# A layer's token scatter: first block in two halves, padding stored by SyncE, x loaded ahead of the waits for slots

**Trace summary.** How to read it: one execution, slowest core, us unless ns; L and a number is a source line. 1 busy time by engine, 2 the same in 40 slices (tenths; PEclk the granted TensorE clock), 3 DMA queues, 4 the chain that set the end, 5 groups by cost and what they waited for, 6 DMA issues and landing times.

```text
span 2014.7 us, 34416 instructions
## 1 busy us (share of the span) xinstructions
PE 1716.4 (85%) x10133; PEld 922.3 (46%) x10133; DVE 1487.5 (74%) x4709; ACT 1056.5 (52%) x2307; POOL 892.9 (44%) x886
## 2 busy tenths in 40 slices
PE   4342499999999998998999889989988998998888
PEld 3342266666666444444444444434444443443266
DVE  5556133333346799999989998899999899999756
ACT  1010133333342466776676676667667666766642
POOL 2776500000121266566556655665665556565200
PEclk9555699999999999999899999999999999999999
DMA  5776333332244343453454345344434534453389
GB/s 182 254 276 216 121 108 108 108 107 87 79 100 95 73 82 67 71 97 54 75 92 67 61 91 82 54 90 74 71 55 95 81 57 91 69 75 64 102 263 352
DMA packets 191739, 218.91 MB, mean 109 GB/s; under 512 B 60567, under 2 KB 154010, under 8 KB 189516
## 3 DMA queue, kind: packets, MB, share of 16 engines
q1 hardware_dynamic: 178892, 182.68, 40.7%
q0 software_dynamic: 12672, 34.10, 5.1%
HBM read 95.70 MB, written 76.69 MB: 86 GB/s over the span
## 4 chain that ended last, share of the span: by engine, by line
PE 57%; DVE 17%; ACT 8%; issue 3%; DMA 1%; SPq 1%; ACTq 0%; DVEq 0%
PE c_ps L1041 11%; PE c_ps L993 10%; PE c_ps L941 8%; PE c_ps L959 8%; PE c_ps L980 8%; ACT at_prob L1322 6%; DVE c_ps L1210 6%; DVE c_ps L1180 5%; PE c_ps L1059 5%; DVE c_mp L1185 3%; PE c_ps L1109 2%; DVE c_mp L1180 2%; ACT c_part L1310 2%; PE c_ps L949 1%; PE c_ps L1033 1%
## 5 line engine op out<-in xcount | busy, mean ns | idle before, releaser
L1322 ACT ACTIVATE at_prob<-c_ps 128x512 f32<-128x512 f32 (+2 forms) x1248 | 647.3, 568 | 244.1 <-DVE c_ps L1210 201.6
L1210 DVE TENSOR_TENSOR c_ps<-c_ps,att_bias 128x240 f32<-128x240 f32 (+2 forms) x896 | 381.2, 439 | 83.7 <-PE c_ps L980 76.1
L1180 DVE CUSTOM_DVE_ANT_1 c_ps<-c_ps,att_biasT 128x512 f32<-128x512 f32 x600 | 408.1, 707 | 26.0 <-PE c_ps L959 23.3
L993 PE MATMUL c_ps<-at_prob,c_vst 128*32 128x512 f32 (+3 forms) x3072 | 328.6, 500 | 46.7 <-ACT at_prob L1322 46.6
L980 PE MATMUL c_ps<-at_qst,at_kst 99*128 99x512 bf16 (+3 forms) x1152 | 318.8, 334 | 23.1 <-ACT at_prob L1322 19.0
L959 PE MATMUL c_ps<-at_kst,at_qst 96*128 96x512 bf16 (+3 forms) x1152 | 298.8, 332 | 20.7 <-ACT at_prob L1322 16.0
L1041 PE MATMUL c_ps<-ffn_wgu,ffn_xT 128*128 x544 | 260.2, 601 | 2.4 <-ACT ffn_xT L1363 1.8
L1429 POOL TENSOR_TENSOR c_ra<-c_qkf,att_cos 128x512 f32<-128x512 f32 x64 | 81.4, 1272 | 398.5 <-ACT c_qkf L1296 398.4
L1236 DVE SCALAR_TENSOR_TENSOR ffn_th<-ffn_th,c_ps 128x256 f32<-128x256 f32 x136 | 57.3, 421 | 255.2 <-ACT ffn_th L1369 255.2
L980 PEld LDWEIGHTS c_ps<-at_qst,at_kst 99*128 99x128 bf16 x1152 | 99.7, 98 | 270.9 <-issue 97.7
L1185 DVE TENSOR_REDUCE c_mp<-c_ps 128x1 f32<-128x384 f32 (+3 forms) x352 | 217.4, 633 | 0.0
(11 more groups left out here) (146 smaller groups left out, 2401.1 us busy)
## 6 DMA issues: line engine op xcount, KB each, us to landing
at_qst<-c_part SPq DMA_DIRECT2D x144, 128.0 KB, 4.4
at_kst<-c_part SPq DMA_DIRECT2D x144, 128.0 KB, 5.8
ffn_x<-queue_x SPq DMA_DIRECT2D x136, 128.0 KB, 2.0
tiles_y<-ffn_y SPq DMA_DIRECT2D x136, 128.0 KB, 1.7
at_xb<-in_x SPq DMA_DIRECT2D x8, 1024.0 KB, 6.0
xT<-a_xT SPq DMA_DIRECT2D x8, 1024.0 KB, 11.8
att_xT<-xT SPq DMA_DIRECT2D x8, 1024.0 KB, 5.7
gate<-at_z SPq DMA_DIRECT2D x32, 256.0 KB, 2.4
```

The costliest lines, as they stand in the source:

```text
L993: ins = M.matmul(o_ps[32 * h:32 * h + 32, c0:c1], vst[:, g, kt, h, :], prob[:, (kt * G + h) % PS, c0 - kt * P:c1 - kt * P], start=(kt == 0 ...
L1180: ins = V.tensor_tensor_reduce(out=scores, in0=scores, in1=table, scale=1.0, scalar=LOWEST, op0=ALU.add, op1=ALU.max, accum_out=out[:, h, ...
L1210: V.tensor_tensor(near, near, bias[:, j * G + h:j * G + h + per, 0:w], ALU.add).then_inc(biased, 1)
L1322: nc.scalar.activation(prob[:, at:at + per, c:e], bank(u, "piece", q)[:, 0:per * (e - c)].rearrange("p (h k) -> p h k", h=per), ACT.Exp).t ...
```

**Timings so far.**

| what | value |
|---|---|
| median of 3 executions | 2022.38 us (2015.89 to 2022.74) |
| profiled execution, its time / its span | 2016.5 us / 2014.7 us |
| busy share of the span | PE 85%, DVE 74%, ACT 52%, POOL 44% |
| 100 to 150 us | PE 23.24, DVE 29.26, ACT 6.64, POOL 36.92 us busy; granted clock 0.53; DMA 0.75 |
| 200 to 250 us | PE 19.32, DVE 5.33, ACT 6.98, POOL 28.09 us busy; granted clock 0.67; DMA 0.38 |
| 250 to 300 us | PE 50.00, DVE 20.09, ACT 17.11, POOL 0 us busy; granted clock 1.00; DMA 0.36 |

**Computes.**

```python
xn = _layernorm(x, axis=-1)                 # x: (8, 1024, 256) f32
s = _L0_attn_ref(xn, ...)                   # causal attention, 16 heads, relative bias
g = _silu(_L0_ffn_ref(xn, ...))             # 8 experts, each token goes to its top 2
x = x + s * g

# in _L0_ffn_ref
logits = h @ router_weight.T
probs = jax.nn.softmax(logits, axis=-1)
top_v, top_i = jax.lax.top_k(probs, K)      # K = 2
top_v = top_v / top_v.sum(axis=-1, keepdims=True)
# per expert: out = silu(gate) * up @ dp.T, weighted by top_v and summed
```

**Change tried.** All loops over blocks are unrolled, and the list of blocks becomes two halves of the first block (4 tiles each) and 7 whole ones. The load of the first half is the first DMA issued. The load of block k+2 is issued before the stores of block k, which wait for the slots of block k. Padding is no longer 8 indirect DMAs of GpSimd with row numbers by partition: each queue gets 128 further rows of capacity, and SyncE reads each queue's end into a register and stores a whole tile of zeros there. The conversion of the `lower` matrix and the bias vector come after the first half's normalization.

```diff
-QCAP = B * S
+QCAP = B * S + P
...
+        BLOCKS = [(0, 0, T // 2), (0, T // 2, T // 2)] + [(b, 0, T) for b in range(1, B)]
+        NBLK = len(BLOCKS)
+        TILE0 = [sum(nt for _, _, nt in BLOCKS[:k]) for k in range(NBLK)]
...
+            def load(k):
+                b, t0, nt = BLOCKS[k]
+                rows = slice(b * S + t0 * P, b * S + (t0 + nt) * P)
+                sp.dma_start(xb[:, k % 2, 0:nt], x[rows, :].rearrange("(t p) d -> p t d", p=P)
+                             ).then_inc(x_loaded[k % 2], 16)
...
+            load(0)
+            for dst, name in ((ident, "ident"), (wr, "wr"), (lowerf, "lower"),
                               (rev, "rev"), (eoff, "eoff"), (fone, "fone")):
                 sp.dma_start(dst[:], cst[name]).then_inc(cst_loaded, 16)
             sp.dma_start(rel[0:NBUCKET, :], cst["rel"]).then_inc(cst_loaded, 16)
...
-            load(0, 0)
-            load(1, 1)
+            load(1)
...
-            with sp.Fori(0, B // 2 - 1) as i:
-                for j in range(2):
-                    blk = i * 2 + j
-                    store(blk, j)
-                    sp.wait_ge(xn_ready, blk * T + T)
-                    load(blk + 2, j)
-                    for_later(blk)
-            for j in range(2):
-                store(B - 2 + j, j)
-                for_later(B - 2 + j)
+            for k in range(NBLK):
+                if k + 2 < NBLK:
+                    sp.wait_ge(xn_ready, TILE0[k + 1])
+                    load(k + 2)
+                store(k)
+                if k >= 1:
+                    for_later(k - 1)
+            sp.wait_ge(pad_ready, 1)
+            for e in range(E):
+                row = nc.sync.value_load(padi[0:1, e:e + 1], min_val=0, max_val=DUMMY - P)
+                sp.dma_start(xs[bass.ds(row, P), :], zero[:]).then_inc(pad_done, 16)
...
-            with pool.Fori(0, B // 2) as i:
-                for j in range(2):
-                    scatter(i * 2 + j, j)
-
-            pool.wait_ge(zero_ready, 1)
-            pool.wait_ge(pad_ready, 1)
-            for e in range(E):
-                nc.gpsimd.indirect_dma_start(
-                    xs[:, :], bass.IndirectOffsetOnAxis(ap=padi[:, e:e + 1], axis=0),
-                    zero[:], None, bounds_check=NROW - 1, oob_is_err=False).then_inc(pad_done, 16)
+            for k, (_, _, nt) in enumerate(BLOCKS):
+                pool.wait_ge(xn_ready, TILE0[k] + nt)
+                pool.wait_ge(slot_ready, k + 1)
+                pool.sem_inc(ppassed, 1)
                 for c in range(2):
-                    for t in range(T):
+                    for t in range(nt):
                         nc.gpsimd.indirect_dma_start(
-                            xs[:, :], bass.IndirectOffsetOnAxis(ap=slot[:, j, c * T + t:c * T + t + 1], axis=0),
-                            xn[:, j, t, :], None).then_inc(scattered[j], 16)
+                            xs[:, :], bass.IndirectOffsetOnAxis(ap=slot[:, k % 2, c * T + t:c * T + t + 1], axis=0),
+                            xn[:, k % 2, t, :], None).then_inc(scattered[k % 2], 16)
...
+            norms(0)
+            for k, (_, _, nt) in enumerate(BLOCKS):
+                j = k % 2
+                if k >= 2:
+                    v.wait_ge(scattered[j], 32 * past_tiles(k))
+                    v.wait_ge(xnT_psum, TILE0[k - 1] // 2)
+                for t in range(nt):
                     V.tensor_scalar(xn[:, j, t, :], xb[:, j, t, :], mv[:, j, t, 0:1], rstd[:, j, t:t + 1],
                                     ALU.subtract, ALU.mult).then_inc(xn_ready, 1)
...
+                if k == 0:
+                    v.wait_ge(cst_loaded, CST)
+                    V.tensor_copy(lower[:], lowerf[:]).then_inc(lower_ready, 1)
+                    v.wait_ge(f_psum, 1)
+                    V.tensor_copy(fsb[:], ps[0:H, 4:6, 0:NREL]).then_inc(f_ready, 1)
+                if k + 1 < NBLK:
+                    norms(k + 1)
...
             seq(V.tensor_copy(cnt[:], ps[:, 3, 0:E]))
+            V.tensor_tensor(padi[:], cnt[0:1, :], eoff[0:1, 0, :], ALU.add).then_inc(pad_ready, 1)
```

More of the change, by code:

```diff
@@ L114, in phase_a @@
         cnti = sb("cnti", [P, E], I32)
-        pcol = sb("pcol", [P, 1])
         padend = sb("padend", [P, E])
         padf = sb("padf", [P, E])
-        padg = sb("padg", [P, E])
-        padi = sb("padi", [P, E], U32)
+        padi = sb("padi", [1, E], I32)
         tiles = sb("tiles", [1, E])
@@ L150, in phase_a @@
         pad_done = sem("pad_done")
+        lower_ready = sem("lower_ready")
         f_psum = sem("f_psum")
@@ L156, in phase_a, with past_tiles @@
         CST = 16 * 7
-        def pairs(eng, body):
-            for j in range(2):
-                body(0, j, False)
-            with eng.Fori(1, B // 2 - 1) as i:
-                for j in range(2):
-                    body(i, j, False)
-            for j in range(2):
-                body(B // 2 - 1, j, j == 1)
+        BLOCKS = [(0, 0, T // 2), (0, T // 2, T // 2)] + [(b, 0, T) for b in range(1, B)]
+        NBLK = len(BLOCKS)
+        TILE0 = [sum(nt for _, _, nt in BLOCKS[:k]) for k in range(NBLK)]
+        def past_tiles(k):
+            return sum(nt for _, _, nt in BLOCKS[k % 2:k:2])
         block = ctx.enter_context(nc.Block())
@@ L171, in _, with store @@
         def _(sp):
-            for dst, name in ((wr, "wr"), (ident, "ident"), (lowerf, "lower"),
+            def load(k):
[3 more added lines that the diff above has]
+                             ).then_inc(x_loaded[k % 2], 16)
+            def store(k):
+                b, t0, nt = BLOCKS[k]
+                j = k % 2
+                sp.wait_ge(xT_ready, (TILE0[k] + nt) // 2)
+                sp.dma_start(xT_dram[b, :, :, t0 * P:(t0 + nt) * P], xT[:, j, :, 0:nt * P]).then_inc(xT_stored[j], 16)
+                sp.wait_ge(slot_ready, k + 1)
+                sp.dma_start(slots_dram[b].rearrange("p (c t) -> p c t", c=2)[:, :, t0:t0 + nt],
+                             slot[:, j].rearrange("p (c t) -> p c t", c=2)[:, :, 0:nt]).then_inc(slot_stored[j], 16)
+                sp.dma_start(dl_dram[b, :, t0:t0 + nt], dl[:, j, 0:nt]).then_inc(slot_stored[j], 16)
+            load(0)
+            for dst, name in ((ident, "ident"), (wr, "wr"), (lowerf, "lower"),
                               (rev, "rev"), (eoff, "eoff"), (fone, "fone")):
@@ L200, in for_later @@
             def for_later(blk):
-                sp.dma_start(ffn["wgu"][:, bass.ds(blk, 1)], cst["wgu"][:, bass.ds(blk, 1)]).then_inc(ffn["loaded"], 16)
-                sp.dma_start(ffn["wd"][:, bass.ds(blk, 1)], cst["wd"][:, bass.ds(blk, 1)]).then_inc(ffn["loaded"], 16)
+                sp.dma_start(ffn["wgu"][:, blk:blk + 1], cst["wgu"][:, blk:blk + 1]).then_inc(ffn["loaded"], 16)
+                sp.dma_start(ffn["wd"][:, blk:blk + 1], cst["wd"][:, blk:blk + 1]).then_inc(ffn["loaded"], 16)
                 share = 2 * H // B
-                sp.dma_start(frow_dram[bass.ds(blk * share, share)],
-                             fvec_dram[bass.ds(blk * share, share), :].unsqueeze(1).to_broadcast([share, P, NREL])
+                sp.dma_start(frow_dram[blk * share:(blk + 1) * share],
+                             fvec_dram[blk * share:(blk + 1) * share, :].unsqueeze(1).to_broadcast([share, P, NREL])
                              ).then_inc(f_stored, 16)
             sp.wait_ge(f_stored, 16)
-            with sp.Fori(0, B // 2 - 1) as i:
-                for j in range(2):
-                    blk = i * 2 + j
-                    store(blk, j)
-                    sp.wait_ge(xn_ready, blk * T + T)
-                    load(blk + 2, j)
-                    for_later(blk)
-            for j in range(2):
-                store(B - 2 + j, j)
-                for_later(B - 2 + j)
-            for j in range(2):
-                sp.wait_ge(xT_stored[j], 16 * (B // 2))
-                sp.wait_ge(slot_stored[j], 32 * (B // 2))
+            for k in range(NBLK):
[9 more added lines that the diff above has]
+                sp.dma_start(xs[bass.ds(row, P), :], zero[:]).then_inc(pad_done, 16)
+            for j in range(2):
+                sp.wait_ge(xT_stored[j], 16 * ((NBLK + 1 - j) // 2))
+                sp.wait_ge(slot_stored[j], 32 * ((NBLK + 1 - j) // 2))
             sp.wait_ge(f_stored, 16 + 16 * B)
             sp.wait_ge(dummy_done, 16 * E)
+            sp.wait_ge(pad_done, 16 * E)
         @block.gpsimd
@@ L228, in _ @@
             nc.gpsimd.memset(zero[:], 0.0).then_inc(zero_ready, 1)
-            nc.gpsimd.iota(pcol[:], [[0, 1]], channel_multiplier=1,
-                           allow_small_or_imprecise_dtypes=True).then_inc(iota_ready, 1)
             nc.gpsimd.iota(tnum[:], [[1, NX]], channel_multiplier=0,
                            allow_small_or_imprecise_dtypes=True).then_inc(iota_ready, 1)
-            def scatter(blk, j):
-                pool.wait_ge(xn_ready, blk * T + T)
-                pool.wait_ge(slot_ready, blk + 1)
+            for k, (_, _, nt) in enumerate(BLOCKS):
```

(174 more changed lines are left out.)

**Estimate beforehand.** Until the expert stage, GpSimd's indirect stores were taken as the bound, 163 us for the scatters; 10 us from padding plus 9 from scatters, 19 at least (23 without the hole), gave 2001 us, range 1991 to 2010.

**Outcome.** About level: a run takes 0.36% less time than it did.

| | before | after |
|---|---|---|
| median of 6 executions each | 2021.16 us | 2012.87 us |
| lowest to highest | 2015.89 to 2022.74 | 2007.16 to 2014.48 |
| ratio to before, 95% interval | | 0.9964 (0.9946 to 0.9982) |
| span of the profiled execution | 2014.7 us | 2005.3 us |
| first scatter issued | 34.55 us | 26.57 us |

The kernel is 8.3 us faster, less than half of what was forecast. The first scatter leaves 8 us earlier, and the last one ends only 0.5 us earlier.

The account below looks back on a forecast made before the run.

Parts of the forecast that it names:

- the padding: After the last scatter: GpSimd's zero stores from 209.95 to 219.97 us move to SyncE under the last scatters; 10 us go.
- the gaps before late blocks: At five block borders, slots up to 2.70 us late because VectorE waits for x; loading earlier removes 7 us of gaps.
- The early start: Start of the kernel: with half a block loaded first, first scatter near 22 us instead of 34.55, 12 us earlier, mostly not kept.
- The next slots: After the first half block: slots of the second half near 36 us, those of the next block near 53 us.
- a half block keeps GpSimd busy for only 10 us: At the first block's halves: 10 us of scatters against about 8 us of ranking, so most of the early start is lost.
- The feared path: Unrolled blocks bring a hole of 4 us at each of 9 blocks, 36 us, ending at 2037 us; slower: chance 0.04.
- reached the end: Expert stage: it follows the scatter directly, PE busy from 250 us, so the gain of at least 19 us should arrive.

**Why the prediction was right in part and wrong in its sum.**

**The main cause of the 8.3 us is the padding.** With the padding alone moved to SyncE the kernel took 2011.87 us (ratio 0.9945, interval 0.9929 to 0.9960), and with all three parts 2012.87 us (0.9964, 0.9946 to 0.9982). That term was right: 10 us were forecast. Before, GpSimd's padding lasted from 209.95 to 219.97 us; after, nothing lies between the last scatter and the closing wait, and the time from the last scatter's end to the expert stage's first memset fell from 14.05 to 3.24 us, by 10.8. SyncE needs 11.96 us for the eight stores, under the last scatters:

```profile
189.59 11.96 SPq L219 DMA_DIRECT2D queue_x<-a_zero  x8
```

**The step that failed: that the gaps before late blocks come from the late x load.** I forecast that they would go and that the last scatter would end 9 to 13 us earlier. It ended 0.5 us earlier, and three gaps of 5.01, 2.96 and 1.11 us stood before whole blocks. The rows that the forecast was read from show that slots were late, not what made them late. (The longest gap before was 2.77 us, not the 2.70 stated.)

Two normalized-token buffers set the pace: VectorE may normalize a block only when the scatters of the block two before have drained, that is, when their data has left the buffer. From the last scatter out of a buffer to new slots it takes this drain, then the normalization, transposes, copies and logits, and then the ranking. For the changed kernel's fifth block the rows are (GpSimd's last scatter from the buffer, then VectorE's normalization, its read of the logits and its slots):

```profile
75.21 0.97 POOL L239 DMA_INDIRECT queue_x<-at_xn,a_slot  x1 [0.30 <-issue]
...
81.81 2.76 DVE L310 TENSOR_SCALAR at_xn<-at_xb,a_mv,a_rstd 128x256 f32<-128x256 f32 x8 [7.36 <-DMA queue_x<-at_xn,a_slot]
...
93.30 0.23 DVE L322 COPY a_lg<-a_ps 128x64 f32<-128x64 f32 x1 [3.77 <-PE a_ps L409]
...
100.63 0.17 DVE L356 CAST a_slot<-a_slotf 128x16 uint32<-128x16 f32 x1
```

These are 5.6, 11.5 and 7.5 us, 24.6 together, and the scatters that cover them last 20.4. The wait for x lay inside the 11.5 us that TensorE and ScalarE need anyway: VectorE's wait for x fell from 9.0 to 2.8 us and its wait for the logits rose from 13.5 to 24.9.

A third buffer, which takes the drain out of that loop, closed these gaps: the last scatter ended 10.6 us earlier, 8.2 of it from the three gaps and 2.1 from a hole in the last block that is missing there, and the kernel took 2001.51 us. The gaps before the 33rd, 49th, 65th, 81st and 97th scatter add up to 6.5 to 8.2 us beyond the usual 0.30 each in all five kernels with two buffers, whether VectorE waited 0 or 20.4 us for x (from 56 to 190 us); with three buffers they add up to 0.15 us, with a wait for x of 19.5.

One condition belongs to this. The 11.5 us are those of a granted clock of 0.50. From 56 us on, in all six kernels, blocks that did not wait for x took 11.3 to 11.5 us from normalization to logits at 0.50, and 8.3 to 8.5 at 0.70 or 0.71. In the kernel before, two blocks ran at 0.66 and still took 10.5 and 10.7 us, with a wait for x inside; there an earlier x could have shortened the turn. After the change the last five blocks all ran at 0.50, and their turn was no shorter. Why they did is open.

The Trainium skill, page "DMA: Bandwidth & Descriptors", section "Anatomy of one DMA — SWDGE (gpsimd) path", says that a DMA's fixed cost of about 2 us is mostly the wait until the write is confirmed. The traces here agree that there is such a tail: where VectorE waited for a drain it lasted 1.5 to 5.6 us from the end of the last scatter's instruction, and mostly over 3. Whether other transfers make it longer was not tried.

**The early start was mis-sized, and given back at once.** The first scatter was forecast near 22 us and came at 26.57. In the trace the bias matmuls and the second half's root stand in front of the first half's logits; no run was made with another order. The next slots were forecast near 36 and 53 us and came at 39.17 and 55.23, so 4.6 us too late at the start were 2 to 3 by then. That a half block keeps GpSimd busy for only 10 us was foreseen: after the gaps of 3.31 and 6.08 us behind the halves, 112 scatters were left at 56.04 us, against 55.56 before. With the first block whole and x still early, that point was 54.18 us and the last scatter ended at 206.27, 2.9 us earlier than with halves. So the halves are no gain.

**The early loads do help where blocks are halves.** With x loaded late again behind half blocks the last scatter ended at 224.74 us instead of 209.16, and 14.2 us of it came before 112 scatters were left. With SyncE's padding in all four, the last scatter ended at 207.91 us with neither part (and with the loops kept), at 206.27 with the early loads alone, at 224.74 with the halves alone, and at 209.16 with both, each in one profiled execution. The change's second part pays for what its first part costs; together they are worth nothing.

**The feared path did not come.** By the forecast's way to be slower, unrolled blocks bring a hole of 4 us each. Inside blocks the scatters follow at 0.30 to 0.32 us, except for one hole in the last block, and the gaps between blocks end 0.8 us after VectorE's slots.

**Not all of the 11.3 us reached the end.** From the scatters 9 to 13 us were forecast and from the padding 10; at the start of the expert stage 0.5 and 10.8 had come, 11.3 together. The profiled span is 9.4 us shorter and the median 8.3, with an interval of 3.6 to 10.9. From the stage's first memset to the end it took 1791.0 us before and 1792.9 after. In the four further kernels it took 1793.5 to 1797.6, so the profiles differ by more than these 1.9 us among themselves, and the kernel before is the shortest of the six. In the last stretch, of 91.0 us before and 92.9 after, the granted clock was 0.96 and 0.93. No run was made for it; whether the change causes it stays open.

**What to carry to other kernels.**

When a producer works through a ring of buffers, add up one full turn: drain of the consumer, refill, everything up to the release. If that is longer than the work that covers it, an earlier start or an earlier load is given back at the next turn, and another buffer or a shorter turn is what is left (the buffer was tried here, a shorter turn was not). A wait in the trace is worth what it delays: look at whether the next wait on the same engine grows by as much when it goes. And work at the end of the bound engine, as the padding was, pays when another engine can do it in time: here 10.8 us at the start of the next stage.

**What the runs showed of the hardware that was not expected.**

TensorE's share of the turn comes in two lengths. In the changed kernel with its first block left whole, the 32 router matmuls of two blocks took 6.83 and 3.88 us (timeline of TensorE):

```profile
82.21 6.83 PE L408 MATMUL a_ps<-a_wr,a_xT 128*128 128x8 f32 x32
...
108.24 3.88 PE L408 MATMUL a_ps<-a_wr,a_xT 128*128 128x8 f32 x32
```

The stretches around them (length, PE busy and count, granted clock, DMA share, GB/s):

```profile
77.80:89.00 11.20, 10.46 (x48) 0.50 0.68 211
...
103.70:112.20 8.50, 7.55 (x48) 0.70 0.76 241
```

The first runs at half the clock throughout (1.2 GHz), the second has a mean of 0.70, so part of it ran at 2.4 GHz. From normalization to logits it is 11.4 us at 0.50 and 8.5 at 0.70, about 3 us of the turn. What raises the clock for some blocks was not tried.

SyncE can stand still while it issues a load. In the changed kernel, with x loaded early, one such issue took 10.62 us and the next store of `xT` was issued only behind it:

```profile
57.85 10.62 SPq L172 DMA_DIRECT2D at_xb<-in_x  x1
68.52 5.40 SPq L180 DMA_DIRECT2D xT<-a_xT  x1
```

In the kernel before, no issue of x took more than 1.04 us, for two loads. With the third buffer the longest took 11.07 us, and VectorE waited for x the most there of all kernels with early loads.

The hole after the first scatter of the last block is 2.2 to 5.5 us long in five of the six kernels and missing with the third buffer. It took 4.4 to 5.5 us in the three kernels with late x loads, 2.2 and 2.4 in the two with early loads and two buffers. It always falls behind the 113th scatter, in the time in which VectorE builds the table of tiles; with the third buffer both are so as well, so neither explains it. Its cause stays open.
